# Last stage of a fused two-layer image kernel: order of a tile's preparation, output summed in place, stores moved to ScalarE

**Trace summary.** One profiled execution on the slowest core, in us unless ns is written; L12 is line 12 of the kernel. 1 busy time (PEld: TensorE's weight loads), 2 busy tenths in 40 slices (PEclk: granted clock), 3 DMA queues, 4 the chain that ended last, 5 costly groups with the idle time before them and its releaser, 6 DMA issues.

```text
span 28983.2 us, 404110 instructions
## 1 busy us (share of the span) xinstructions
PE 23468.8 (81%) x127364; PEld 17422.8 (60%) x127364; DVE 20002.1 (69%) x22029; ACT 17954.1 (62%) x27104; POOL 14175.1 (49%) x6609
## 2 busy tenths in 40 slices
PE   7887878878778787887878878788787888878887
PEld 5566665666656566565665656656566566665666
DVE  7666676666766667666676666766667666676666
ACT  6566665666656666566665666656666566665666
POOL 4445544455444554445544455444554445544455
PEclk9899998999989999899998999999999999989999
DMA  0111111111111111111101111011110111101111
GB/s 20 34 24 34 22 23 34 24 34 22 23 34 24 34 22 23 34 24 34 24 21 34 24 34 25 21 33 24 33 27 20 33 26 32 28 18 33 27 31 28
DMA packets 993875, 796.04 MB, mean 27 GB/s; under 512 B 78642, under 2 KB 869330, under 8 KB 992564
## 3 DMA queue, kind: packets, MB, share of 16 engines
q1 hardware_dynamic: 992628, 780.08, 12.7%
HBM read 138.57 MB, written 134.22 MB: 9 GB/s over the span
## 4 chain that ended last, share of the span: by engine, by line
PE 49%; DVE 27%; ACT 10%; issue 6%; SPq 3%; DMA 2%; POOL 2%; DVEq 1%; ACTq 0%; POOLq 0%
DVE parts L909 10%; PE ps L880 8%; PE ps L898 6%; PE ps L1081 5%; DVE ps L488 3%; DVE arena L538 3%; PE ps L332 2%; PE ps L363 2%; PE ps L1105 2%; PE ps L592 2%; PE ps L994 2%; PE ps L996 2%; SPq L1291 2%; PE ps L1084 2%; PE ps L1005 2%
## 5 line engine op out<-in xcount | busy, mean ns | idle before, releaser
L957 POOL TENSOR_TENSOR arena<-arena 128x1152 f32<-128x1152 f32 x2080 | 6797.1, 3272 | 743.8 <-ACT arena L945 668.9
L552 POOL TENSOR_TENSOR arena<-arena 128x1024 f32<-128x1024 f32 x2048 | 3971.2, 1971 | 5577.6 <-DVE arena L521 3868.6
L945 ACT ACTIVATE arena<-ps 128x1152 f32<-128x1152 f32 x2080 | 4800.1, 2308 | 1081.5 <-PE ps L898 1081.5
L1258 POOL TENSOR_TENSOR parts<-arena,vectors 64x520 fp32r<-64x520 f32 x2048 | 2882.0, 1407 | 4395.0 <-ACT parts L1142 4286.9
L909 DVE TENSOR_REDUCE parts<-ps 128x128 fp32r<-128x1152 f32 x2080 | 2823.9, 1358 | 1069.7 <-PE ps L880 1065.7
L916 DVE TENSOR_REDUCE arena<-arena 128x128 f32<-128x1152 f32 x2080 | 2813.5, 1353 | 304.7 <-ACT arena L945 268.4
L1081 PE MATMUL ps<-parts,w_conv 128*128 128x512 f32 x9216 | 2640.6, 433 | 273.5 <-DVE parts L1202 273.5
L880 PE MATMUL ps<-parts 128*128 128x128 f32 x18720 | 2506.8, 281 | 296.1 <-ACT parts L930 296.1
L880 PEld LDWEIGHTS ps<-parts 128*128 128x128 f32 x18720 | 2507.1, 201 | 371.2 <-ACT parts L930 298.9
L889 PE MATMUL ps<-tables,arena 128*128 128x128 f32 x18720 | 2470.0, 278 | 113.0 <-POOL arena L957 113.0
L1081 PEld LDWEIGHTS ps<-parts,w_conv 128*128 128x128 f32 x9216 | 1775.5, 197 | 1215.5 <-DVE parts L1202 572.8
(11 more groups left out here) (171 smaller groups left out, 48012.2 us busy)
## 6 DMA issues: line engine op xcount, KB each, us to landing
arena<-arena SPq DMA_DIRECT2D x2048, 128.0 KB, 2.5
x_chan<-x_dram SPq DMA_DIRECT2D x512, 256.0 KB, 3.9
out_dram<-arena SPq DMA_DIRECT2D x1024, 128.0 KB, 2.6
arena<-arena SPq DMA_DIRECT2D x384, 152.0 KB
arena<-arena SPq DMA_DIRECT2D x128, 384.0 KB, 8.6
arena<-arena SPq DMA_DIRECT2D x384, 108.0 KB, 2.7
arena<-arena SPq DMA_DIRECT2D x64, 512.0 KB, 5.2
arena<-arena SPq DMA_DIRECT2D x64, 480.0 KB, 7.3
```

The source lines that it names most:

```text
L552: pool.tensor_tensor(pv[:, r], pb[:, r].unsqueeze(4).broadcast_to(shape), v[:, r].unsqueeze(2).broadcast_to(shape), ALU.mult).then_inc(s_p ...
L945: act.activation(EE[q % 2].rearrange("p (n b t) -> p b t n", b=3, t=3), logits(q), ACT.Exp).then_inc(s_filt_exp, 1)
L957: pool.tensor_tensor(d, e, win, ALU.mult).then_inc(s_filt_products, 1)
L1258: pool.tensor_tensor(lay3(XW2[mu % 2], XPW)[part_], x_rows, vec_of("unit")[part_].unsqueeze(2).broadcast_to([C, 4, XPW]), ALU.mult).then_i ...
```

**Old kernel.**

| what | value |
|---|---|
| time, median of 3 runs (lowest to highest) | 28985.33 us (28983.82 to 28986.07) |
| time of the profiled execution; its span | 28985.02 us; 28983.2 us |
| busy: PE, VectorE, ScalarE, GpSimd | 81%, 69%, 62%, 49% of the span |
| second image: stage f begins; output begins; first VectorE operation of the next image | 1640.7, 1819.7, 1856.8 us |
| granted clock, 1695 to 1783 us (convolution, as tenths of full speed 10) | 10.0 |
| DMA, 1819 to 1854 us (output); 1825 to 1832 us | 177 GB/s; 211 GB/s |
| moves of a chunk, L1285 | 4 x 128 KB, issued in 2.97 us, 2.5 us from issue to landing |
| stores L1291; loads L1315 | 128 KB, 2.6 us to landing; 256 KB, 3.9 us to landing |

**Reference program.**

```python
        x = x + fft_out
        xn2 = layernorm(jnp.transpose(x, (0, 2, 3, 1)), norm2_g, norm2_b)
        xn2 = jnp.transpose(xn2, (0, 3, 1, 2))
        y = hardswish(dwconv3(conv1x1(xn2, ffn1_w), ffn_dw_w))
        s = jnp.mean(y, axis=(2, 3), keepdims=True)
        s = jax.nn.relu(conv1x1(s, se1_w, se1_b))
        s = hardsigmoid(conv1x1(s, se2_w, se2_b))
        y = y * s
        y = conv1x1(y, ffn2_w, ffn2_b)
        return x + y
```

**Change tried.** In each step of stage f, ScalarE makes the high part of the coming tile (with its wait for the moved rows) right after the first tile's relu, ahead of Ln and Exp, and VectorE makes the low part ahead of the scaling. The sum of the output goes into x_chan itself, so the four buffers and VectorE's wait for stores are gone. ScalarE issues the stores, each pair of chunks as two DMAs of 256 KB; SyncE waits for each pair's store to land and then loads that pair of the next image. One table load of ScalarE at the head of each image is done once, ahead of the loop.

```diff
@@ f_act, step
                 for m, y in first:
                     relu3(m, first_bank(m, u))
+                if isinstance(k, int) and k == 2:
+                    act.wait_ge(s_image_borders_zeroed, (im + 1) * 2)
+                    moved(1, 1, 0)
+                for m, y in coming:
+                    if norm or k <= NCH:
+                        moved(k, u, rnd)
+                    part1(m, first_bank(m, (u + 1) % 4), y)
                 if norm:
                     act.wait_ge(s_var4, im * NCH + k + 1)
                     act.activation(RSE, bank(1), ACT.Ln, bias=vec_of("eps")).then_inc(s_ln4, 1)
...
-                if isinstance(k, int) and k == 2:
-                    act.wait_ge(s_image_borders_zeroed, (im + 1) * 2)
-                    moved(1, 1, 0)
-                for m, y in coming:
-                    if norm or k <= NCH:
-                        moved(k, u, rnd)
-                    part1(m, first_bank(m, (u + 1) % 4), y)
@@ f_act, end
+            for j in range(NCH // 2):
+                act.wait_ge(s_out_ready, im * NCH + 2 * j + 2)
+                cols = slice(j * 2 * CH, (j + 1) * 2 * CH)
+                for h in range(2):
+                    act.dma_start(halves(out)[bass.ds(im, 1), h, :, cols].squeeze(0),
+                                  XC[h * C:(h + 1) * C, cols]).then_inc(s_written[j], 16)
@@ f_dve, step
                 for m, y in first:
                     swish(m, first_bank(m, u), y)
+                for m, y in coming:
+                    part2(m, first_bank(m, (u + 1) % 4), y)
                 if norm:
...
-                for m, y in coming:
-                    part2(m, first_bank(m, (u + 1) % 4), y)
@@ f_dve, output
-            def add_out(k, u, j=0):
+            def add_out(k, u):
+                out_ = XC[:, bass.ds(k * CH, CH)]
                 dve.wait_ge(s_projected, im * NCH + k + 1)
-                if not isinstance(k, int):
-                    dve.wait_ge(s_written[u], (im * (NCH // 4) + j) * 32)
-                dve.scalar_tensor_tensor(out=OB[u], in0=bank(2 + u), scalar=vec_of("ob"),
-                                         in1=XC[:, bass.ds(k * CH, CH)], op0=ALU.add, op1=ALU.add).then_inc(s_out_ready, 1)
+                dve.scalar_tensor_tensor(out=out_, in0=bank(2 + u), scalar=vec_of("ob"),
+                                         in1=out_, op0=ALU.add, op1=ALU.add).then_inc(s_out_ready, 1)
@@ f_sync
-            for u in range(4):
-                store(u, u)
-                if more and u % 2:
-                    x_load(sp, im + 1, u // 2, 0)
-            with sp.Fori(1, NCH // 4 - 1) as k4:
-                for u in range(4):
-                    store(k4 * 4 + u, u)
-                    if more and u % 2:
-                        x_load(sp, im + 1, k4 * 2 + u // 2, 1)
-            for u in range(4):
-                store(NCH - 4 + u, u)
-            for u in range(4):
-                sp.wait_ge(s_written[u], (im + 1) * (NCH * 8))
             if more:
-                x_load(sp, im + 1, NCH // 2 - 2, 1)
-                x_load(sp, im + 1, NCH // 2 - 1, 1)
+                for j in range(NCH // 2):
+                    sp.wait_ge(s_written[j], (im + 1) * 32)
+                    x_load(sp, im + 1, j, 0 if j < XFIRST else 1)
@@ scalar
+            load_set(act, SET_LN_EXP)
             with act.Fori(0, n_img) as im:
-                load_set(act, SET_LN_EXP)
                 pipeline(act, a_act, im)
```

More of the change, by code:

```diff
@@ L159, in build @@
         UE = [part(CH) for _ in range(2)]
-        OB = [area(i * CH, CH) for i in range(4)]
         WS = area(4 * CH, C)
@@ L289, in build @@
         s_rows_moved = [sem(f"s_rows_moved{i}") for i in range(4)]
-        s_written = [sem(f"s_written{i}") for i in range(4)]
+        s_written = [sem(f"s_written{i}") for i in range(NCH // 2)]
         s_x_loaded = [sem(f"s_x_loaded{i}") for i in range(2)]
@@ L1246, in f_dve @@
                 for u in range(4):
-                    add_out(k4 * 4 + u, u, k4)
+                    add_out(k4 * 4 + u, u)
         def f_pool(pool, im):
@@ L1286, in f_sync, with halves @@
                                          lay3(XNE[u % 2][h * C:(h + 1) * C], W)).then_inc(s_rows_moved[u], 16)
[L1287 to L1292, removed]
-            for u in range(4):
-                store(u, u)
-                if more and u % 2:
-                    x_load(sp, im + 1, u // 2, 0)
-            with sp.Fori(1, NCH // 4 - 1) as k4:
-                for u in range(4):
-                    store(k4 * 4 + u, u)
-                    if more and u % 2:
-                        x_load(sp, im + 1, k4 * 2 + u // 2, 1)
-            for u in range(4):
-                store(NCH - 4 + u, u)
-            for u in range(4):
-                sp.wait_ge(s_written[u], (im + 1) * (NCH * 8))
-            if more:
-                x_load(sp, im + 1, NCH // 2 - 2, 1)
-                x_load(sp, im + 1, NCH // 2 - 1, 1)
-        xi = x.rearrange("b c (s h) w -> b s c (h w)", s=2)
+            if more:
+                for j in range(NCH // 2):
+                    sp.wait_ge(s_written[j], (im + 1) * 32)
+                    x_load(sp, im + 1, j, 0 if j < XFIRST else 1)
+        def halves(a):
+            return a.rearrange("b c (s h) w -> b s c (h w)", s=2)
         def x_load(sp, im, j, group):
+            cols = bass.ds(j * 2 * CH, 2 * CH)
             for h in range(2):
-                sp.dma_start(XC[h * C:(h + 1) * C, bass.ds(j * 2 * CH, 2 * CH)],
-                             xi[bass.ds(im, 1), h, :, bass.ds(j * 2 * CH, 2 * CH)].squeeze(0)).then_inc(s_x_loaded[group], 16)
+                sp.dma_start(XC[h * C:(h + 1) * C, cols],
+                             halves(x)[bass.ds(im, 1), h, :, cols].squeeze(0)).then_inc(s_x_loaded[group], 16)
         def load_set(act, n):
@@ L1373, in _ @@
             image(n_img - 1, False)
-            for u in range(4):
-                sp.wait_ge(s_written[u], n_img * NCH * 8)
+            for j in range(NCH // 2):
+                sp.wait_ge(s_written[j], n_img * 32)
         @block.gpsimd
```

**Outcome.** The kernel now needs 1.6% less time.

The changed kernel takes 28530.17 us (median of 4 runs, 28513.03 to 28539.05) against 28984.58 us for the kernel before in the same measurement: ratio 0.9843, 95% interval 0.9826 to 0.986. It is 454 us faster, 14.2 us per image. The profiled execution took 28529.79 us, with a span of 28528.0 us.

The account below looks back on a forecast made before the run. A loop through three engines was taken to set the convolution step; 12 us there plus 11 in the output, 23 us per image, about 720 us over 32 images, gave 28265 us, between 28090 and 28500.

Parts of the forecast that it names:

- TensorE's own time per step: In a convolution step: with the 1.15 us wait for the low part gone, TensorE's own 8.45 us are left.
- The second limit: In the convolution: the moves, 2.2 us until the last starts and 2.5 to land, with ScalarE and VectorE, near 8.7 us.
- The sum for the convolution: In the convolution: steps of about 8.7 us, 0.9 us less in 13 steps, 12 us per image.
- The next image's start: At the image boundary: first matmul 6 us earlier, VectorE's first operation 6 us behind it, near 1846, 11 us less.
- The waits for stores: In the output: VectorE's waits, 2.90 us at one chunk pair, go; its adds end near 1836 us instead of 1853.5.
- the later loads of the next image: After the output: loads other than the first two end near 1866 us as before, well ahead of chunk 4.
- the forecast's way to a slower kernel: In the output: stores hold back first loads until all 8.4 MB moved at 177 GB/s; about 29200 us; slower 0.03.
- The table load at the head of an image: On ScalarE at each image's head: it lay in idle time, so taking it out brings nothing.

**Why the forecast was right in direction and too large.**

The forecast was 28265 us, a gain of 23 us per image: 12 in the convolution, 11 in the output. The kernel took 28530.17 us, a gain of 14.2: 8.6 in the convolution, 5.1 in the output and 0.4 elsewhere. With the rest of the change taken away, the new order of the tile's preparation alone gave 317 us (28668.48 us) and the new output alone 187 us (28798.35 us).

**What makes the kernel faster.** In the kernel before, the loop from the relu of a tile through Ln, Exp, scaling and bias to the next high part and the next tile's matmuls set each step at 9.60 us. That reading was right. The reordering took this chain off the path and gave most of the gain: the convolution fell from 175.4 to 166.8 us per image, and by the same amount with the reordering alone. The output, from the last relu to VectorE's first scaling of the next image, fell from 40.6 to 35.5 us: VectorE no longer waits for stores, was done with its sums 18.3 us after the last relu and no longer last to take up the next image.

**TensorE's own time per step: missed.** The forecast took 1.15 us as TensorE's idle time per step and 8.45 us as its own. That number was the idle time of its weight loads. The matmuls that they serve show only 0.32 us at the same place in the kernel before:

```profile
1714.02 2.17 PE L1081 MATMUL ps<-parts,w_conv 128*128 128x512 f32 x8 [0.32 <-DVE parts L1202]
```

With two of the four moves left out, a step ran on TensorE alone at 8.80 us: 30 convolution matmuls and two float32 matmul pairs of 0.86 us each. So the most that could be won was 0.80 us a step, not 1.15, and neither idle time in the trace gives it.

**The second limit: seen, but set too short.** The forecast put the loop high part, Ln, Exp, scaling, bias, four moves, high part at 8.7 us. It does limit the changed kernel, though not from the start: of the twelve steps from the stage's second relu to its 26th the first four take 8.83 us each, TensorE's own pace, and the other eight 9.02 us, as means over all images. In one image seven turns of the loop took 9.13 us each. The shortest was 8.87 us: 3.64 us to the end of the bias, 2.48 to the issue of the last move, 2.46 for it to land and 0.29 to the next high part. The forecast had about 2.2 us for the issues, 2.5 for the landing and, by what is left of its 8.7, 4.0 for the engines; so the issues were what it had too short. In one turn of the seven the last move took 3.40 us to land, where the forecast had the median of 2.5 us for every landing. Leaving out two moves brought the time from 28530 to 28374.64 us. Of the 5.0 us per image in the convolution, 2.9 us came in the steps that the loop had set and 2.2 us at the start of the stage, where the first high part waits for its moves. The Trainium skill, "DMA: Bandwidth & Descriptors", section "Anatomy of one DMA — SWDGE (gpsimd) path", puts most of the fixed cost of about 2 us of a DMA issued by GpSimd into the confirmation that the data landed. The moves here are issued by SyncE; they took about as long, 2.5 us in the median for 128 KB within SBUF, and no run here shows how that time divides. The loop pays it once per step, after three waits of 0.78 us for the issues ahead of the last.

**The sum for the convolution: missed.** The forecast counted 13 steps that gain 0.9 us each, 12 us. As means over all images, the twelve steps from the second relu to the 26th went from 9.59 to 8.96 us, 0.63 us each or 7.5 us, and the two ends of the stage gave 1.1 us more: together 8.6 us. Up to the first convolution matmul nothing was gained, as the wait for the moved rows now stands ahead of the normalisation: 22.0 us from the first centring before (1640.68 to 1662.68) and 22.2 after (1627.65 to 1649.88). The first relu comes 0.5 us later than before and the second 1.7 us earlier. Behind the 26th, where no chunk is normalised any more, 0.6 us were lost.

**The next image's start: the main miss.** The forecast followed VectorE and the DMA queues and let the next image start when its first loads had landed. It estimated that at 21 us after the output's first matmul, and the loads were even sooner: the first centring came 17.8 us after it (1797.80 to 1815.61). Then VectorE's first scaling was to follow 6 us behind that centring, since VectorE would be free. This step failed: it came 12.7 us behind it on the mean (10.4 before), since between the two stands a squaring on ScalarE, and ScalarE, which the change had given the stores, was not free. Its 16 store issues follow one another from 1800.7 to 1819.0 us, up to 1.93 us each, and after the last another 4.6 us pass on the jump to the loop's head before it takes up the chunk that TensorE had ready 7.1 us earlier. As means over the 31 image boundaries, counted from the last relu, the chunk is centred at 24.6 us, the last issue ends at 26.0 and the squaring starts at 31.3: 1.3 us of the delay are issues and 5.4 us the jump behind them. When the stores were moved to SyncE and all else left, the scaling came 6.0 us behind the centring, the output fell from 35.5 to 28.2 us per image and the kernel took 28313.12 us. So it cost 217 us to have ScalarE issue the stores. Without that the output would have gained 12.4 us per image, more than the forecast 11. Of the 265 us by which the forecast missed, the output's shortfall of 5.9 us at each of 31 boundaries makes about 180 and the convolution's of 3.4 us in each of 32 images about 110; some 30 us go the other way, as the rest of the image gained 0.4 us and the forecast had taken 16 us off its sum. The same page of the Trainium skill says, in "Issuing engines are not separate DMA queues", that starting DMAs from several engines only saves the sequencer's time, "which is usually small relative to the DMA itself". Per DMA the trace agrees: 0.77 us median for the issue against 5.5 us to landing. Here the sum of 16 of them on an engine with compute work to take up, and the jump that could start only behind them, were what the path paid for.

**What held.** The waits for stores went, the adds ran at TensorE's pace (VectorE ended 18.3 us after the last relu), the later loads of the next image delayed nothing that shows (the rest of the image took 688.1 us, 688.5 before), and stores of pairs did not hold back the first loads for long (first centring 22.8 us after the last relu, 30.3 before): the forecast's way to a slower kernel did not come about. The table load at the head of an image had ended at 1822.9 us in the kernel before, where ScalarE then waited until 1848.4, so it lay in idle time as forecast.

**Left open.** The 4.6 us behind ScalarE's last store issue lie between the branch at the end of the image loop (1819.10) and the next instruction of its sequencer (1823.76), and two DMAs on the queue of instructions (q14, 8 KB each) run in them, at 1820.8 and 1822.2. Every jump to the head of this loop shows such a gap: in the median 5.2 us on ScalarE in the changed kernel, 3.1 with the stores on SyncE and 2.4 in the kernel before, and in these two it ends about 18 us or more before the chunk is centred; on VectorE, the last to finish the image in the kernel before, 3.7 us. That the gap is the fetch of the instructions at the loop's head, and that the busy DMA engines draw it out, fits these numbers, but no run tests it. The two parts alone add up to 50 us more than both together; this was not pursued.

**What to carry to other kernels.**

When a change hands DMA issues to another engine, add them up on that engine's own timeline and see what it is to do next: 16 issues in 18.3 us, and the jump to the loop's head behind them, delayed the next image by 7 us, while the transfers themselves did so by 0.6 us at most. An engine that ends a loop early makes that jump for nothing; the one that ends it last pays for it. When a chain is taken off the path, write down the next loop with its DMA landings at their slow values, and take the floor of an engine from matmul starts in a full stretch, not from the idle time of its weight loads. Two limits that lie 0.2 to 0.3 us apart per step (8.80 and 9.02 or 9.13 us here) will share what was won from the first.

**What the runs showed of the hardware.**

Over the 35 us from the start of the output's stores the changed kernel moved 242 GB/s (1800 to 1835 us), where the kernel before, whose stores and sums waited for one another, moved 177 (1819 to 1854 us). The changed kernel's traffic between 1818 and 1825 us was

```profile
DMA packets 774, 2.56 MB, mean 365 GB/s; under 512 B 155, under 2 KB 155, under 8 KB 771
```

With the stores on SyncE's queue too it was 241 GB/s over 35 us (1793 to 1828), and 310 GB/s between 1814 and 1821 us.

The time for issuing a store on ScalarE was not the same for all:

```profile
L1192 ACTq DMA_DIRECT2D out_dram<-x_chan x512: 501/773/2177, 911.2 to 28523.9; - x171
```

The first six of an image's 16 took 0.50 to 0.56 us each, as means over the images, and the later ten 0.83 to 1.27 us; by then SyncE was issuing loads. When SyncE issued stores and loads in turn, 15 of the 16 stores took 0.49 to 0.60 us and one 1.13, although the DMA engines were 93% busy (1800 to 1814 us). So busy DMA engines alone do not make the issue of a store longer; that it is two engines issuing at the same time fits, and was not tested further.

The jump from the end of the image loop to its head took ScalarE 2.4 us in the median in the kernel before, 3.1 with the stores on SyncE and 5.2 in the changed kernel, where the DMA engines were fully busy while it ran.
